# A hybrid of linear attention, feed-forward and state-space layers: passes merged four states at a time, with an interleaved copy of B

## Chip, core and metric

The kernel runs on one core of a Trainium2 chip. The metric is the device time of one execution in microseconds. All data is float32.

## What is computed

The input x has 32 sequences of 256 steps with 128 channels. Four layers follow one another, each with a residual: linear attention, a gated feed-forward layer, a state-space layer, and the same feed-forward layer again, each on the layer norm of its input. The change touches the state-space layer alone. Cut to that:

```
xc, z = split(x @ W_in);  xc = silu(causal_conv4(xc) + conv_b)     # 256 inner channels
B     = (xc @ W_xproj)[..., 16:]                                   # 16 state rows a step
delta = softplus(xc @ W_dt + b_dt);  dx = delta * xc
for each step t, channel d, state n:
    s[d,n] = exp(delta[d] * A[d,n]) * s[d,n] + dx[d] * B[n]
    y[d]   = sum_n s[d,n] * B[n] + Dp[d] * xc[d]
out = (y * silu(z)) @ W_out
```

## The kernel before

`later_layers` computes the last three layers. A unit is two sequences, 512 columns (16 units, NU). The 256 inner channels are two halves of 128 partitions; with 16 states that is 32 recurrences a unit, each one scan along the 512 columns. They are done in 16 passes k of two states (GS = 2): passes 0 to 7 are the first half's eight pairs, 8 to 15 the second half's. A pass has these steps:

- decay: ScalarE computes exp(delta * A) of each state into one of three PSUM slots (`exps`, L1319). It is one pass ahead.
- drive: dx * B for both states into one of eight slots of `states`. GpSimd does it for passes 0, 1, 4, 5, 8, 9, 12 (`drive`, L882; when, stands in POOL_PLAN), VectorE for the other nine, two passes ahead (L932).
- scan: VectorE, two instructions, in place (L944).
- read: GpSimd multiplies the states by B in place (`read`, L888), for 12 of the 16 passes; then TensorE turns and sums the product into `ps_y` (`total`, L1075, three passes later).
- Passes 0, 1, 8 and 9 are read otherwise: their four states lie interleaved by column (t, state) in a pair of slots, TensorE transposes them in four pieces (`lift`, L1092), ScalarE copies each (L1311), and TensorE multiplies by a diagonal form of B, `b_diag` (`multiply`). That form is made by four DMAs that put each B row on every fourth partition, and by a mask on GpSimd (`mask_b`, L873).

Each engine works through its own list in a fixed order, written out in one loop over u and k per engine; semaphores tie them together. GpSimd, in pass k: the drives that POOL_PLAN lists for k, the mask at k = 1, the four layer-norm operations of unit u + 2 at k = 4 (`gpsimd_rstd`), dx of unit u + 1 at k = 11 (`take_dx`, L866), and then read k. A drive waits until its slot is free (`await_slot`) and until B's chunk has landed. VectorE in pass k: `take_y` (k = 4 and 12), drive k + 2 where it is its own, scan k, statistics at k = 3.

Beside the passes of unit u the engines prepare unit u + 1 and u + 2: convolution, z, B and dt products on TensorE (`conv`, `z_matrix`, `b_matrix`, `dt_matrix`), silu, softplus and copies on ScalarE. `copy_dx` puts dx of a half in PSUM for VectorE's drives. B comes out of TensorE as 16 rows; SyncE stores them in DRAM (`spread_b`, L838) and loads them back to all 128 partitions in four chunks of four rows (L846, 1 MB each), and then the pieces of the diagonal (L850).

## Time and profile before

| | |
|---|---|
| runs shown | 1231.8, 1232.23, 1228.54 us (median 1231.8) |
| the profiled execution's own time | 1228.36 us |
| its span, first to last instruction | 1226.7 us |
| granted TensorE clock, mean | 0.957 |
| VectorE (DVE) busy | 1124.8 us, 92% |
| GpSimd (POOL) busy | 1101.9 us, 90% |
| TensorE (PE) busy | 1023.7 us, 83% |
| ScalarE (ACT) busy | 870.4 us, 71% |

Busy times are unions of an engine's instructions over the whole span. The first layer takes about the first fifth, the first feed-forward layer runs until about 350 us, the sixteen units follow, and the last feed-forward layer closes. In the rows below L882 is line 882 of the kernel; "x2" is a merged piece of two instructions, whose time is given for both together; `[1.26 <-ACT ...]` is idle time of the engine before the piece and what ended it.

### The profile page before, as it was taken

What the parts mean: (1) busy time and instruction counts of PE and PEld (TensorE: products, weight loads), DVE (VectorE), ACT (ScalarE), POOL (GpSimd) and SP (SyncE); (2) the same over time, 40 slices, a digit from 0 to 9 for tenths busy, and PEclk for the clock granted to TensorE, in tenths of its full rate; (3) what the DMA queues carried; (4) which work ended last, traced back from release to release, by engine and by line L of the source; (5) the groups of instructions that cost most, each with busy time, mean ns of one, the idle gap of its engine ahead of it and who ended that gap; (6) DMA issues with size and microseconds to landing.
All of it is one profiled execution on the core that took longest, in us unless ns stands there. A gap on an engine that the chain in (4) does not pass through costs nothing.

```text
span 1226.7 us, 19899 instructions
## 1 busy us (share of the span) xinstructions
PE 1023.7 (83%) x6336; PEld 721.3 (59%) x6336; DVE 1124.8 (92%) x1644; ACT 870.4 (71%) x1571; POOL 1101.9 (90%) x803
## 2 busy tenths in 40 slices
PE   5999999958977987888878879888788887885798
PEld 3666666746644555565655646556556565563576
DVE  4999999978759999999999999999999999999978
ACT  3444444438668788788788887888878878875685
POOL 5888888859658999999999999999999999999886
PEclk9999999979999999999899999998999999988899
DMA  5000000000033123032130330312303213030012
GB/s 191 1 1 0 0 0 0 1 0 2 1 147 147 42 106 147 1 148 98 51 147 2 147 146 2 148 50 99 147 1 148 98 51 147 2 147 1 1 44 95
DMA packets 17911, 82.99 MB, mean 68 GB/s; under 512 B 3872, under 2 KB 4640, under 8 KB 9504
## 3 DMA queue, kind: packets, MB, share of 16 engines
q1 hardware_dynamic: 17824, 81.90, 16.9%
q8 instruction: 46, 0.75, 0.2%
q14 instruction: 41, 0.34, 0.1%
HBM read 77.17 MB, written 4.72 MB: 67 GB/s over the span
## 4 chain that ended last, share of the span: by engine, by line
POOL 38%; issue 13%; PE 11%; DVE 9%; ACT 7%; POOLq 0%; DVEq 0%; ACTq 0%
POOL mamba_states L888 19%; POOL mamba_states L882 13%; DVE mamba_states L944 5%; PE mamba_ps L1009 4%; ACT mamba_ps L1319 2%; POOL mamba_dx L866 2%; PE mamba_ps L1006 1%; PE mamba_ps L672 1%; POOL mamba_b_diag L873 1%; PE mamba_ps L667 1%; PE mamba_ps L656 1%; DVE mamba_states L932 1%; DVE ffn_stats L618 1%; POOL mamba_rstd L146 1%; DVE mamba_ps L611 1%
## 5 line engine op out<-in xcount | busy, mean ns | idle before, releaser
L944 DVE TENSOR_TENSOR_SCAN mamba_states<-mamba_ps,mamba_states 128x512 f32<-128x512 f32 x512 | 587.3, 1204 | 24.3 <-ACT mamba_ps L1319 21.5
L888 POOL TENSOR_TENSOR mamba_states<-mamba_states,mamba_b_all 128x1024 f32<-128x1024 f32 x192 | 451.4, 2370 | 13.1 <-DVE mamba_states L944 13.1
L1319 ACT ACTIVATE mamba_ps<-mamba_delta,mamba_a_neg 128x510 f32<-128x510 f32 x512 | 345.3, 687 | 96.9 <-DVE mamba_states L944 96.7
L882 POOL TENSOR_TENSOR mamba_states<-mamba_dx,mamba_b_all 128x1024 f32<-128x1024 f32 x112 | 264.5, 2383 | 0.1
L1009 PE MATMUL mamba_ps<-ident,mamba_states 128*128 128x128 f32 x1536 | 222.6, 294 | 19.1 <-POOL mamba_states L888 19.0
L1009 PEld LDWEIGHTS mamba_ps<-ident,mamba_states 128*128 128x128 f32 x1536 | 186.7, 151 | 80.7 <-issue 46.2
L932 DVE TENSOR_TENSOR mamba_states<-mamba_ps,mamba_b_all 128x1024 f32<-128x1024 f32 x144 | 173.2, 1203 | 5.8 <-issue 5.8
L394 PE MATMUL att_ps_sum<-att_kv,att_triangle 128*128 128x288 f32 x512 | 142.0, 410 | 18.8 <-POOL att_kv L264 18.0
L264 POOL TENSOR_TENSOR att_kv<-att_qk,att_v_one 128x1152 f32<-128x1152 f32 x64 | 137.7, 2172 | 8.9 <-DVE att_qk L307 7.6
L1006 PE MATMUL mamba_ps<-mamba_xt,conv_w 128*128 128x512 f32 x256 | 119.9, 601 | 5.8 <-ACT mamba_z_gate L1240 5.8
L394 PEld LDWEIGHTS att_ps_sum<-att_kv,att_triangle 128*128 128x128 f32 x512 | 91.1, 190 | 50.2 <-POOL att_kv L264 21.6
L1311 ACT COPY mamba_lifted_st<-mamba_ps 128x512 f32<-128x512 f32 x128 | 74.7, 584 | 53.6 <-PE mamba_ps L1092 53.6
L1092 PE MATMUL mamba_ps<-ident,mamba_states 128*128 128x128 f32 x512 | 79.6, 279 | 32.5 <-ACT mamba_lifted_st L1311 32.5
L325 DVE TENSOR_REDUCE att_num_den<-att_prod 128x144 f32<-128x1152 f32 x64 | 91.0, 1422 | 12.2 <-ACT att_prod L488 11.1
L316 DVE TENSOR_TENSOR att_prod<-att_ps_sum,att_qk 128x576 f32<-128x576 f32 x128 | 94.4, 738 | 4.8 <-PE att_ps_sum L394 4.8
L1092 PEld LDWEIGHTS mamba_ps<-ident,mamba_states 128*128 128x128 f32 x512 | 58.7, 142 | 61.9 <-issue 59.5
L1006 PEld LDWEIGHTS mamba_ps<-mamba_xt,conv_w 128*128 128x128 f32 x256 | 45.0, 190 | 48.0 <-issue 39.5
L1115 PE MATMUL mamba_ps<-ident,mamba_y_rows 128*128 128x128 f32 x128 | 23.2, 312 | 48.2 <-ACT mamba_delta L1291 48.2
L158 ACT ACTIVATE att_xn<-x_res,att_shift,att_rstd 128x128 f32 (+1 forms) x64 | 26.3, 482 | 49.9 <-POOL att_shift L149 49.9
L1006 PE MATMUL mamba_ps<-mamba_xc,w_dt 128*128 128x512 f32 x128 | 61.6, 605 | 0.0
L683 ACT ACTIVATE mamba_b_all<-x_res,ffn_shift,ffn_rstd 128x128 f32<-128x128 f32 x128 | 52.7, 485 | 12.0 <-POOL ffn_shift L596 12.0
L1009 PE MATMUL mamba_ps<-mamba_lifted_st,mamba_b_diag 128*32 128x128 f32 x1024 | 55.2, 288 | 1.7 <-ACT mamba_lifted_st L1311 1.4
(135 smaller groups left out, 1763.5 us busy)
## 6 DMA issues: line engine op xcount, KB each, us to landing
mamba_b_all<-b_rows SPq DMA_DIRECT2D x64, 1024.0 KB, 8.1
mamba_b_diag<-b_rows SPq DMA_DIRECT2D x64, 64.0 KB, 9.8
out_x<-x_res SPq DMA_DIRECT2D x16, 256.0 KB, 2.0
x_res<-in_x SPq DMA_DIRECT2D x1, 3584.0 KB, 13.6
x_res<-in_x SPq DMA_DIRECT2D x1, 512.0 KB, 3.9
conv_w<-in_conv_w SPq DMA_DIRECT2D x1, 512.0 KB, 4.5
b_rows<-mamba_b_t SPq DMA_DIRECT2D x16, 32.0 KB, 1.6
w_in<-in_W_in SPq DMA_DIRECT2D x1, 256.0 KB, 9.9
```

What stands on the lines that cost most here:

```text
L264: nc.gpsimd.tensor_tensor(kv[:, s, t], k.broadcast_to([P, H, HE, HD]), v.broadcast_to([P, H, HE, HD]), ALU.mult).then_inc(kv_ready, 1)
L316: nc.vector.tensor_tensor(out, sums, q.unsqueeze(3).broadcast_to([P, NBK, HB, HE, HD]), ALU.mult).then_inc(prod_ready, 1)
L325: nc.vector.tensor_reduce(num_den[:, t], prod[:, t, :, :, 0:HD + t], AX_X, ALU.add).then_inc(reduced, 1)
L394: op = nc.tensor.matmul(ps_sum[:, n % 2, b, 0:BC], triangle[:], kv[:, s, t, h:h + HB].rearrange("p h e d -> p (h e d)"), start=True, stop= ...
L882: nc.gpsimd.tensor_tensor(pair(k), dx[:, u % 2, h, :].unsqueeze(1).broadcast_to([P, GS, UC]), b_all[:, u % 2, GS * j:GS * (j + 1), :], ALU ...
L888: nc.gpsimd.tensor_tensor(states[:, k % NSC], states[:, k % NSC], b_all[:, u % 2, GS * j:GS * (j + 1), :], ALU.mult).then_inc(read_out, 1)
L932: nc.vector.tensor_tensor(pair(k), ps_dx.unsqueeze(1).broadcast_to([P, GS, UC]), b_all[:, u % 2, GS * j:GS * (j + 1), :], ALU.mult).then_i ...
L944: nc.vector.tensor_tensor_scan(flat, decay[:, n % ND].rearrange("p s t -> p (s t)"), flat, 0.0, ALU.mult, ALU.add).then_inc(scanned, 1)
L1006: return nc.tensor.matmul(out, lhsT, rhs, start=start, stop=stop)
L1009: return nc.tensor.matmul(out, lhsT, rhs, start=start, stop=stop, is_transpose=turned, skip_group_check=True)
L1092: op = nc.tensor.transpose(ps_st[:, b * P:(b + 1) * P], quad(k)[:, c0:c0 + P], consts["ident"][:])
L1319: nc.scalar.activation(decay[:, n % ND, :, 1:SEQ], seqs(delta[:, u % 2, h, :])[:, :, 1:SEQ], ACT.Exp, scale=a_neg[:, h, GS * j + g:GS * j ...
```

## The change

Half of all passes (0, 1, 4, 5, 8, 9, 12, 13) get the interleaved form of `states`, from unit 1 on; unit 0 keeps the old form for passes 4, 5, 12 and 13.

- Drives: for two passes together GpSimd issues one instruction of 2048 elements. Its output and its B operand are contiguous, dx is repeated four times in the innermost dimension. Pass 13's drive goes from VectorE to GpSimd with it. POOL_PLAN puts the drives at k = 0, 6, 8 and 13 (before: 0, 1, 6, 8, 14).
- For that B's chunks 0 and 2 are loaded interleaved: a DMA within DRAM writes a copy with the four rows' elements side by side (`b_quads`), and `load_chunk` loads that one.
- Reads: passes 4, 5 and passes 12, 13 are read by one instruction each, at k = 5 and k = 13, which writes the products to a buffer `prods`, from which `total` takes them.
- The diagonal: `b_diag` is loaded from a DRAM buffer that is zero but for its diagonal, into which a DMA writes the B values one by one (`b_diagonals`). The mask on GpSimd goes.
- Layer norm of the state-space layer: only the power stays on GpSimd; VectorE gets an addition and a product of four elements (`vector_var`, `vector_shift`).
- `delta` and `dx` have one buffer for the first half and two for the second.
- Places that move: take_dx from k = 11 to 12, the first dt product from 4 to 5, the transposes of u + 2 from 11 to 12, two convolution taps from 15 to 14, copy_dx of the second half from 6 to 4.

```diff
-    POOL_DRIVES = (0, 1, 4, 5, 8, 9, 12)
-    POOL_PLAN = {0: (4,), 1: (5,), 6: (8, 9), 8: (12,), 14: (NI, NI + 1)}
+    POOL_DRIVES = (0, 1, 4, 5, 8, 9, 12, 13)
+    POOL_PLAN = {0: (4, 5,), 6: (8, 9,), 8: (12, 13,), 13: (NI, NI + 1,)}
+    MIXED = (0, 4, 8, 12)
+    MIXED_CHUNKS = tuple(k // 2 for k in MIXED if k < NJ)
...
+        def is_mixed(u, k):
+            return u > 0 and k // 2 * 2 in MIXED and k not in QUAD_OF
...
             if j in QUAD_OF:
                 eng.wait_ge(lifted, lifts_to(v, j))
+            elif is_mixed(v, j):
+                eng.wait_ge(read_out, reads_to(v, j // 2 * 2 + 1))
+            elif is_mixed(u, k):
+                eng.wait_ge(summed, reads_to(v, j // 2 * 2 + 1))
...
+            def load_chunk(u, c):
+                slot = b_all[:, u % 2, c * CN:(c + 1) * CN, :]
+                if u > 0 and c in MIXED_CHUNKS:
+                    sp.wait_ge(quad_stored[c], 16 * u)
+                    sp.dma_start(slot.rearrange("p r c -> p (r c)"),
+                                 quad_dram[u % 2, MIXED_CHUNKS.index(c)].partition_broadcast(P)).then_inc(
+                                     b_chunk[c], 16)
+                else:
+                    sp.dma_start(slot, b_dram[u % 2, c * CN:(c + 1) * CN, :].partition_broadcast(P)).then_inc(
+                        b_chunk[c], 16)
...
+                if u > 0:
+                    for c in MIXED_CHUNKS:
+                        sp.dma_start(quad_dram[u % 2, MIXED_CHUNKS.index(c)].rearrange("(t r) -> r t", r=CN),
+                                     b_dram[u % 2, c * CN:(c + 1) * CN, :],
+                                     allow_slow_non_contiguous=True).then_inc(quad_stored[c], 16)
...
-                for i, g in enumerate(GROUPS):
-                    for r in range(QN):
-                        sp.dma_start(b_diag[r:P:QN, u % 2, i, :],
-                                     b_dram[u % 2, QN * g + r, :].partition_broadcast(TB)).then_inc(diag_loaded, 16)
+                sp.dma_start(diagonal.rearrange("l (r b t) -> l r b t", r=QN, t=TB)[:, :, :, 0],
+                             b_dram[u % 2, 0:QN, :].rearrange("r (b l) -> l r b", l=TB),
+                             allow_slow_non_contiguous=True).then_inc(diag_stored, 16)
+                sp.wait_ge(diag_stored, 16 * (u + 1))
+                sp.dma_start(b_diag[:, u % 2, :],
+                             diag_dram[u % 2, 0:P * UC].rearrange("(p c) -> p c", p=P)).then_inc(diag_loaded, 16)
...
             def drive(u, k):
+                c = GS * j // CN
...
+                if k in MIXED and u > 0:
+                    rows = b_all[:, u % 2, c * CN:(c + 1) * CN, :].rearrange("p r c -> p (r c)")
+                    nc.gpsimd.tensor_tensor(quad(k).rearrange("p (t r) -> p t r", r=QN),
+                                            dx[:, half(u, h), :].unsqueeze(2).broadcast_to([P, UC, QN]),
+                                            rows.rearrange("p (t r) -> p t r", r=QN),
+                                            ALU.mult).then_inc(pool_driven, 2)
+                elif k - 1 not in MIXED or u == 0:
...
             def read(u, k):
+                if is_mixed(u, k):
+                    if k % 2 == 1:
+                        v, l = (u, k - NJ) if k >= NJ else (u - 1, k + NJ)
+                        pool.wait_ge(scanned, (u * NI + k + 1) * GS)
+                        pool.wait_ge(summed, reads_to(v, l))
+                        nc.gpsimd.tensor_tensor(prods[:].rearrange("p r t -> p t r"),
+                                                quad(k).rearrange("p (t r) -> p t r", r=QN),
+                                                rows.rearrange("p (t r) -> p t r", r=QN),
+                                                ALU.mult).then_inc(read_out, 2)
+                    return
...
+                source = prods[:, k % 2 * GS:k % 2 * GS + GS] if is_mixed(u, k) else states[:, k % NSC]
...
-                    if k == 4 and nxt:
+                    if k == 5 and nxt:
                         dt_matrix(u + 1, 0)
...
-                    if k == 6:
+                    if k == 4:
                         copy_dx(u, 1)
```

## Rows read from the trace of the kernel before

**Rows 1.** Timeline of VectorE: start, length (us), piece, idle before.
```profile
855.51 2.33 DVE L944 TENSOR_TENSOR_SCAN mamba_states<-mamba_ps,mamba_states 128x512 f32<-128x512 f32 x2
...
868.66 2.34 DVE L944 TENSOR_TENSOR_SCAN mamba_states<-mamba_ps,mamba_states 128x512 f32<-128x512 f32 x2
...
872.03 4.56 DVE L944 TENSOR_TENSOR_SCAN mamba_states<-mamba_ps,mamba_states 128x512 f32<-128x512 f32 x4
877.85 2.34 DVE L944 TENSOR_TENSOR_SCAN mamba_states<-mamba_ps,mamba_states 128x512 f32<-128x512 f32 x2 [1.26 <-ACT mamba_ps L1319]
...
881.22 2.33 DVE L944 TENSOR_TENSOR_SCAN mamba_states<-mamba_ps,mamba_states 128x512 f32<-128x512 f32 x2
...
889.05 1.20 DVE L932 TENSOR_TENSOR mamba_states<-mamba_ps,mamba_b_all 128x1024 f32<-128x1024 f32 x1
890.17 2.33 DVE L944 TENSOR_TENSOR_SCAN mamba_states<-mamba_ps,mamba_states 128x512 f32<-128x512 f32 x2
...
905.31 2.33 DVE L944 TENSOR_TENSOR_SCAN mamba_states<-mamba_ps,mamba_states 128x512 f32<-128x512 f32 x2
```

**Rows 2.** One stretch: length, busy us (instructions) per engine, clock, DMA share, GB/s.
```profile
842.70:892.50 49.80, 43.10 (x297) 29.45 (x296) 48.34 (x53) 40.81 (x68) 49.18 (x26) 0.97 0.23 91
```

**Rows 3.** Groups by form: count | busy us, mean ns | idle before, ended by.
```profile
L888 POOL TENSOR_TENSOR mamba_states<-mamba_states,mamba_b_all 128x1024 f32<-128x1024 f32 x192 | 451.4, 2370 | 13.1 <-DVE mamba_states L944 13.1
...
L882 POOL TENSOR_TENSOR mamba_states<-mamba_dx,mamba_b_all 128x1024 f32<-128x1024 f32 x112 | 264.5, 2383 | 0.1
...
L264 POOL TENSOR_TENSOR att_kv<-att_qk,att_v_one 128x1152 f32<-128x1152 f32 x64 | 137.7, 2172 | 8.9 <-DVE att_qk L307 7.6 <-issue 0.5
...
L591 POOL TENSOR_TENSOR mamba_b_all<-mamba_b_all 128x512 f32<-128x512 f32 x32 | 33.3, 1039 | 12.9 <-PE mamba_ps L656 12.9
...
L873 POOL TENSOR_TENSOR mamba_b_diag<-mamba_b_diag,mamba_same_t 128x512 f32<-128x512 f32 x16 | 20.4, 1276 | 0.0
...
L271 POOL TENSOR_TENSOR att_state<-att_total_q,att_same_head 128x144 f32<-128x144 f32 x32 | 15.7, 490 | 1.2 <-ACT att_total_q L483 1.0
...
L1300 ACT COPY mamba_ps<-mamba_dx 128x512 f32<-128x512 f32 x32 | 18.7, 583 | 1.3 <-POOL mamba_dx L866 1.3
```

**Rows 4.** Timeline of GpSimd in the same unit.
```profile
852.42 4.74 POOL L882 TENSOR_TENSOR mamba_states<-mamba_dx,mamba_b_all 128x1024 f32<-128x1024 f32 x2
...
872.29 0.20 POOL L141 TENSOR_TENSOR mamba_var_eps<-mamba_mean_var,eps 128x4 f32<-128x4 f32 x1
...
872.78 1.01 POOL L146 TENSOR_TENSOR mamba_rstd<-mamba_var_eps,neg_half 128x4 f32<-128x4 f32 x1
...
874.02 4.69 POOL L888 TENSOR_TENSOR mamba_states<-mamba_states,mamba_b_all 128x1024 f32<-128x1024 f32 x2
878.65 4.75 POOL L882 TENSOR_TENSOR mamba_states<-mamba_dx,mamba_b_all 128x1024 f32<-128x1024 f32 x2
```

**Rows 5.** Timelines of TensorE and of ScalarE.
```profile
849.96 0.60 PE L1092 MATMUL mamba_ps<-ident,mamba_states 128*128 128x128 f32 x4
...
871.03 1.98 PE L1006 MATMUL mamba_ps<-mamba_xc,w_dt 128*128 128x512 f32 x4
...
874.66 0.60 PE L1092 MATMUL mamba_ps<-ident,mamba_states 128*128 128x128 f32 x4
...
874.59 0.68 ACT L1280 ACTIVATE mamba_dt_ln1p<-mamba_ps,b_dt 128x512 f32<-128x512 f32 x1
...
877.08 0.67 ACT L1319 ACTIVATE mamba_ps<-mamba_delta,mamba_a_neg 128x510 f32<-128x510 f32 x1
```

**Rows 6.** SyncE's issues, the landing of b_all's chunks there, and the load of w_b.
```profile
871.89 0.32 SPq L838 DMA_DIRECT2D b_rows<-mamba_b_t  x1
873.48 2.02 SPq L846 DMA_DIRECT2D mamba_b_all<-b_rows  x4
...
DMA to landing us min/median/max: 4.6/8.9/11.9
...
w_b<-in_W_xproj SPq DMA_DIRECT2D x1, 16.0 KB, 5.0
```

140 lines of the change are left out of this document (84 added, 56 removed).

## The prediction

> **What bounds the kernel now.** I read the stretches of single units first, then the groups of GpSimd (POOL) and VectorE (DVE), then both engines in order of time over one unit, then what the waiting engine waited for.
>
> A unit of the joined layers takes 49.80 us: the first scan of one starts at 855.51, that of the next at 905.31 [rows 1]. In such a stretch POOL is busy 49.18 us and DVE 48.34 [rows 2]. So two engines are full at once. DVE's only idle time of size is 1.26 us before pass 7, whose decay ScalarE (ACT) delivers late [rows 1]; POOL waits 13.1 us in the whole run, all before reads that catch up with a scan [rows 3]. A saving on one of the two alone is therefore worth little, and what decides is which result is handed over last. The tightest handover: the drives of passes 8 and 9 start at 878.65 and take 4.75 us for two, so the first is there at about 881.04; DVE begins scan 8 at 881.22 [rows 1, 4]. The slack is under 0.2 us.
>
> **What the change does to POOL.** Its instruction costs follow a straight line: 490 ns for 144 elements, 1276 for 512 and 2370 for 1024 give 182 ns plus 2.14 ns an element where two different operands are streamed [rows 3]. The squaring of 512 elements, both of whose operands are one row, takes 1039 ns: 182 plus 1.67 an element. The outer product of the first layer (1152 elements, one operand repeated eight times in its innermost dimension) takes 2172: 182 plus 1.73 [rows 3].
> - Four-state drive (2048 elements, dx repeated four times innermost). The trace has none. Bounds: 182 + 2048 x 1.67 = 3.61 us, and 182 + 2048 x 2.14 = 4.56 us. It is nearest to the row with an eightfold repeat (1.73); with half the repeats I take 1.80, so 3.87 us. Before, two drives take 4.75 [rows 4]: 0.9 saved, four times a unit.
> - Four-state read (2048 elements, two different contiguous operands, results scattered 2 KB apart). Bounds: 3.61 us by the squared row's rate, and 4.9, the line's 4.56 and some 7% (seven drives of a unit, four of which scatter their results today, have a mean of 2383 ns beside 2370 of reads that don't, so scattering has cost some per cent at most). Two separate reads take 4.69 [rows 4]; less one fixed cost that is 4.51, and with a little for the scattering I take 4.57. For the forecast's own range 4.4 is the lower end.
> - Drive 13 moves to POOL: its share is in the four-state drive. The mask (1.28) goes [rows 3], and so do three operations of 0.20 each; the power (1.01) stays [rows 4].
> POOL's work per unit is then 4 x 3.83 (start to start) + 2 x 4.53 + 8 x 2.33 + dx 2.33 + 1.02 = 46.4 us instead of 49.3. It has 3 us to spare.
>
> **What it does to DVE.** One drive less: 889.05 to 890.17, 1.12 us start to start [rows 1]. Two four-element operations are added: between 0 and 0.4 us together (0.20 each on POOL [rows 4]); I take 0.10, as DVE's short operations overlap. The scans of passes 4, 5, 12 and 13 get a step of 16 bytes; passes 0, 1, 8 and 9 have it today, and their scans are as far apart (2.25 us a pass at 855.51 and 881.22) as those of pass 4 without it (868.66 to 870.91) [rows 1]: nothing. Net 1.02 us less, if nothing comes late. DVE would need 48.8 us.
>
> **What comes late.** The merge makes the order coarser exactly where the slack is under 0.2 us. Before: reads 4 and 5 run from 874.02, drives 8 and 9 from 878.65 [rows 4]. Only read 5, 2.3 us, has to lie between scan 5's end and drive 8. Scans 5 and 6 are the four from 872.03, 1.12 apart, so scan 5 ends at 874.36. After: the read of passes 4 and 5 is one instruction that can't start before scan 5 ends, and the four-state drive for 8 and 9 stands behind it on POOL and must be complete before scan 8. From the end of scan 5: 4.53 + 3.87 + 0.08 for each of two semaphores (an allowance, no row) = 8.55, say 8.5 us (own ends: 8.2 and 9.6). DVE's own way from there to scan 8, with the 1.26 us ACT wait in it, is 881.22 - 874.36 = 6.86 us [rows 1]. So scan 8 comes 1.65 us later than before (1.3 to 2.75).
> Per unit: + 1.65 - 1.02 = + 0.6 us, so a period of 50.4.
>
> Do other handovers add to it? The four-state drive for the next unit's passes 0 and 1 (now ahead of read 13) needs the last lift of passes 8 and 9, which PE starts at 849.96, 5.5 us before the next unit's scan 0 at 855.51 [rows 1, 5]; it ends 849.96 + 0.6 + 3.9 = 854.5, 1 us early, and the drives of today start at 852.42 [rows 4]. Read 12/13, reads 14, 15 and drive 4/5 (4.53 + 4.66 + 3.87 = 13.1) then end 12 us into the unit; scan 4 is due at 868.66 - 855.51 = 13.15. Reads 2, 3 and the power end at 17.5, before scan 5 ends at 18.85. Each has a us of slack or more at my prices, none at the upper bounds.
>
> **PE and ACT.** The first dt product (1.98 us at 871.03, pass 4) moves behind pass 5, the copy of dx to PSUM (0.58 [rows 3]) from pass 6 to pass 4, where it waits for drive 7. Queued behind that copy on ACT are decays 6, a lift copy and the softplus block (from 874.59); behind these is decay 7 (877.08), for which DVE waits already [rows 1, 5]. Counted from scan 0 at 855.51: drive 7 ends at 16.6, when scan 5 begins (872.03), copy dx at 17.2; decay, lift copy and decay (0.67, 0.58, 0.67) end at 19.1. On PE the dt product only changes places with work that ends before the lift at 874.66, so dt is ready there, at 19.2 to 19.3. The softplus block takes 2.49 (874.59 to 877.08), decay 7 0.67: it ends at 22.5, against 877.75 - 855.51 = 22.24 now [rows 5]. So DVE's wait before pass 7 grows from 1.26 to about 1.5 us. This lies inside the 8.5 us and costs nothing as long as scan 8 waits for POOL; if that cover goes, it costs 0.3 us a unit. The transposes and convolution taps that move by one pass on PE find it busy for 43.1 us of 49.8 [rows 2]: nothing.
>
> **The transfers.** The stored B rows are followed 1.6 us later by the loads (871.89, 873.48), the first chunk lands 4.6 us after its issue [rows 6]. In between now stand two copies of 2048 single elements each, DRAM to DRAM. The first chunk is needed by the drive at about 900.9, so there is cover for 900.9 - 873.5 - 4.6 = 22.8 us. Bounds for the copies: 1.6 us (what the store of the 32 KB of B takes) and, by the loading of w_b, 256 runs of 64 bytes in 5.0 us beside other loads, 16 times as much, 54 us, if they spread over 16 engines as that one (3.4 us over 16 runs each, 0.21 us a run, 256 runs) [rows 6]. I take them as hidden: most of the 5.0 us was other loads' time. The diagonal goes the same way, after the chunks, and is needed only 15 us into the next unit.
> The Trainium skill, "DMA: Bandwidth & Descriptors", sections "Why a DMA increments its semaphore by 16 and not by 1" and "Rules for kernel authors", speaks against this: a strided innermost dimension becomes one descriptor per element, and the number of engines follows the slowest dimension, here 4 rows, so 4 engines and not 16. No row of this trace shows a copy of that form. By that rule the cover holds only up to 22.8 us / 1024 = 22 ns an element, without it up to 89 ns.
>
> **Sum.** 15 units with merged passes x 0.6 = + 9.0 us; unit 0 has the old form with one more drive on POOL (+ 2.33 - 1.28 - 0.6 = + 0.45) and one less on DVE (- 1.02): - 0.3, between the two. The first feed-forward steps and the tail: 0. Together + 8.7 us on the profiled execution's 1228.36 (its span 1226.7 and 1.7 around it), which lies 3.4 us under the median of 1231.8. Forecast 1240 us. With the own ends of the two four-state prices, 1.3 - 1.02 and 2.75 - 1.02 a unit: + 4 to + 26, so 1236 to 1258 as this case's own range.
>
> **Rivals.**
> 1. Not slower: the four-state instructions are cheap. If a line of four B values and a repeated dx are as cheap as one row squared (1.67 an element), both cost 3.6 us and the way from scan 5 to scan 8 is 7.3 us. ACT's late decay 7 gives 6.86 + 0.3 = 7.2, so POOL still sets it. Period 49.8 + 0.5 - 1.02 = 49.3; over 15 units - 7.5, with unit 0's - 0.3: 1224. A unit changes by read + drive - 7.72 us (0.16 of semaphores less 6.86 and 1.02), so it decides from a sum under 7.5 us. For: the eightfold repeat costs 1.73. Against: the read has two different operands, and all such rows lie on the 2.14 line. Chance 0.22.
> 2. Slower: the element copies outlast their cover of 22.8 us. Every us over it delays the drive of the next unit's pass 0 by one, 15 times. At an assumed 30 ns on 4 engines the copies take 31 us: + 8 a unit, + 120, about 1350. For: 4096 separate elements, and no slack once gone. Against: the queue has nothing else to do then. Chance 0.14.
> 3. The stall at scan 8 and the drive saved cancel: within 3.7 us. It needs read plus drive of 7.5 to 8.0 us, at the lower ends of both prices. Chance 0.12.
> The forecast: 0.52.
>
> **Range.** 1221 to 1262 takes in rivals 1 and 3 and the upper price, and leaves out rival 2. Within 0.3% is 3.7 us either way, about what can be told from no change. Faster 0.24 (rival 1 and a little), same 0.13, slower 0.63.
>
> **What would show it.** Right: POOL idle 3 to 4 us a unit, over 1 of it before the four-state read of passes 4 and 5, ended by DVE's scan, most of the rest before the drive for the next unit's pass 0, which waits for the last lift; DVE waiting before pass 8 for POOL's four-state drive, near 1.3 us, beside a wait for ACT before pass 7 of 1.5; four-state drives near 3.9 us, reads near 4.6; a period of 50.4. Wrong: four-state reads under 4.1 us or drives under 3.5 (rival 1); DVE or POOL waiting for a landing of b_all (rival 2); DVE waiting before pass 0 or 4 for a drive (my slack of 1 us was not there).

## The result and the profile after

The changed kernel takes 1406.4 us (median of 4 runs, 1400.9 to 1422.2) against 1231.2 us before: a ratio of 1.141, 95% interval 1.137 to 1.146. Ratios are taken over the executions in the faster of the chip's two states; one of these four, 1422.2 us, and one of experiment 12's were in the slower. The forecast was 1240 us. The profiled execution has a span of 1399.2 us, 172.5 more than before. From the start of pass 0 of one unit to that of the next it is 57 to 64 us instead of 49.8 to 50.3, and unit 0 begins 4.0 us later.

The page of the changed kernel, its engines' busy time and its DMA packets:

```profile
PE 1067.6 (76%) x6336; PEld 759.2 (54%) x6336; DVE 1165.6 (83%) x1659; ACT 873.1 (62%) x1571; POOL 1058.4 (76%) x666
...
DMA packets 112017, 83.90 MB, mean 60 GB/s; under 512 B 97721, under 2 KB 98489, under 8 KB 103609
```

No engine is near full any more. One unit in numbers, the view by stretches, with the columns of [rows 2] (length, then busy time of PE, its weight loads, DVE, ACT and POOL, clock, DMA share, GB/s):

```profile
848.30:910.00 61.70, 44.75 (x286) 30.93 (x286) 50.93 (x54) 41.18 (x68) 45.59 (x17) 0.89 0.43 70
```

POOL is busy 45.6 us of 61.7, where it was 49.2 of 49.8 [rows 2]. The granted clock of TensorE is 0.89 here and was 0.97; over the span it is 0.899 against 0.957. DVE does one drive less and is yet busy 50.9 us, where it was 48.3: something in it got longer. The groups by form (count, busy us and mean ns, idle before it and what ended that), which answer to [rows 3]:

```profile
L954 POOL TENSOR_TENSOR mamba_states<-mamba_states,mamba_b_all 128x1024 f32<-128x1024 f32 x132 | 310.6, 2372 | 13.4 <-DVE mamba_states L1009 13.3
L931 POOL TENSOR_TENSOR mamba_states<-mamba_dx,mamba_b_all 128x2048 f32<-128x2048 f32 x60 | 231.6, 3860 | 154.6 <-DMA mamba_b_all<-b_quads 154.6
L948 POOL TENSOR_TENSOR mamba_prods<-mamba_states,mamba_b_all 128x2048 f32<-128x2048 f32 x30 | 137.2, 4573 | 61.3 <-issue 61.3
...
L169 DVE SCALAR_TENSOR_TENSOR mamba_shift<-mamba_mean_var,mamba_rstd 128x4 f32<-128x4 f32 x16 | 33.6, 2100 | 0.0
...
L156 DVE TENSOR_SCALAR mamba_var_eps<-mamba_mean_var 128x4 f32<-128x4 f32 x16 | 20.5, 1284 | 0.5
```

Three things are to be seen. The new GpSimd instructions cost what was forecast: drive 3.86 us, read 4.57. The drive waited 154.6 us for the interleaved chunks of B. And two VectorE operations of four elements each take 2.1 and 1.3 us.

The timelines of SyncE and GpSimd in one unit (start, length, piece, idle before), which answer to [rows 4, 6]:

```profile
804.71 0.32 SPq L880 DMA_DIRECT2D b_rows<-mamba_b_t  x1
806.27 14.98 SPq L884 DMA_DIRECT2D b_quads<-b_rows  x2
825.58 7.24 SPq L867 DMA_DIRECT2D mamba_b_all<-b_quads  x1
...
838.12 0.32 SPq L867 DMA_DIRECT2D mamba_b_all<-b_quads  x1
...
843.64 3.83 POOL L931 TENSOR_TENSOR mamba_states<-mamba_dx,mamba_b_all 128x2048 f32<-128x2048 f32 x1 [11.72 <-DMA mamba_b_all<-b_quads]
```

SyncE can issue the first chunk's load only when its copy is stored (825.58, 19.3 us after the copies' issue), the third chunk's at 838.12, 31.85 us after it (29.3 to 36.1 in the fifteen units). The first load has landed at 843.64, 18 us after its own issue began, where a first chunk landed 4.6 us after it before [rows 6]; 7.24 of these 18 us SyncE spent on issuing it. So chunk 0's own copy, 19.3 us, lies inside the forecast's cover of 22.8 us. It is the load that is late, while the other copy is still being stored. From the store of B to the first use it is 38.9 us.

### The profile page after: what moved, and what is told of

The parts are those of the page before. It is cut to its first block, busy times and chain, and to the rows that moved or that the text cites. A ratio compares the mean times of both kernels' runs of the same rounds, so it can differ in the third digit from the quotient of the medians.

```text
span 1399.2 us, 19943 instructions
## 1 busy us (share of the span) xinstructions
PE 1067.6 (76%) x6336; PEld 759.2 (54%) x6336; DVE 1165.6 (83%) x1659; ACT 873.1 (62%) x1571; POOL 1058.4 (76%) x666
## 2 busy tenths in 40 slices
DMA packets 112017, 83.90 MB, mean 60 GB/s; under 512 B 97721, under 2 KB 98489, under 8 KB 103609
## 4 chain that ended last, share of the span: by engine, by line
DMA 19%; PE 17%; DVE 13%; ACT 12%; issue 11%; POOL 8%; SPq 0%; POOLq 0%; DVEq 0%; ACTq 0%
DMA mamba_b_all<-b_quads 17%; DVE mamba_states L1009 8%; PE mamba_ps L1079 8%; POOL mamba_prods L948 5%; PE mamba_ps L1076 4%; ACT mamba_ps L1396 3%; ACT L1343 1%; DMA b_quads<-b_rows 1%; POOL mamba_states L931 1%; DVE mamba_states L997 1%; POOL mamba_states L954 1%; PE mamba_ps L1163 1%; ACT mamba_ps L1358 1%; ACT mamba_dt_ln1p L1356 1%; PE mamba_ps L692 1%
## 5 line engine op out<-in xcount | busy, mean ns | idle before, releaser
L931 POOL TENSOR_TENSOR mamba_states<-mamba_dx,mamba_b_all 128x2048 f32<-128x2048 f32 x60 | 231.6, 3860 | 154.6 <-DMA mamba_b_all<-b_quads 154.6
L954 POOL TENSOR_TENSOR mamba_states<-mamba_states,mamba_b_all 128x1024 f32<-128x1024 f32 x132 | 310.6, 2372 | 13.4 <-DVE mamba_states L1009 13.3
L997 DVE TENSOR_TENSOR mamba_states<-mamba_ps,mamba_b_all 128x1024 f32<-128x1024 f32 x128 | 154.2, 1204 | 97.6 <-issue 91.8
L948 POOL TENSOR_TENSOR mamba_prods<-mamba_states,mamba_b_all 128x2048 f32<-128x2048 f32 x30 | 137.2, 4573 | 61.3 <-issue 61.3
L1079 PE MATMUL mamba_ps<-ident,mamba_prods 128*128 128x128 f32 x480 | 84.0, 349 | 113.6 <-POOL mamba_prods L948 113.6
L1079 PE MATMUL mamba_ps<-ident,mamba_states 128*128 128x128 f32 x1056 | 159.8, 304 | 12.1 <-POOL mamba_states L954 12.1
L1079 PEld LDWEIGHTS mamba_ps<-ident,mamba_states 128*128 128x128 f32 x1056 | 137.4, 158 | 51.2 <-issue 36.1
L414 PE MATMUL att_ps_sum<-att_kv,att_triangle 128*128 128x288 f32 x512 | 142.0, 410 | 18.9 <-POOL att_kv L284 18.1
L1079 PEld LDWEIGHTS mamba_ps<-ident,mamba_prods 128*128 128x128 f32 x480 | 77.1, 185 | 125.2 <-POOL mamba_prods L948 117.8
L1076 PE MATMUL mamba_ps<-mamba_xt,conv_w 128*128 128x512 f32 x256 | 125.5, 633 | 3.3 <-ACT mamba_z_gate L1316 3.3
L414 PEld LDWEIGHTS att_ps_sum<-att_kv,att_triangle 128*128 128x128 f32 x512 | 91.1, 190 | 50.3 <-POOL att_kv L284 21.7
L1163 PE MATMUL mamba_ps<-ident,mamba_states 128*128 128x128 f32 x512 | 81.2, 282 | 42.7 <-ACT mamba_lifted_st L1388 42.6
L1163 PEld LDWEIGHTS mamba_ps<-ident,mamba_states 128*128 128x128 f32 x512 | 59.4, 144 | 73.2 <-issue 61.2
L1076 PEld LDWEIGHTS mamba_ps<-mamba_xt,conv_w 128*128 128x128 f32 x256 | 50.4, 209 | 56.6 <-issue 50.7
L703 ACT ACTIVATE mamba_b_all<-x_res,ffn_shift,ffn_rstd 128x128 f32<-128x128 f32 x128 | 52.6, 485 | 16.6 <-POOL ffn_shift L616 16.6
```

The costliest lines, as they stand in the source:

```text
L414: op = nc.tensor.matmul(ps_sum[:, n % 2, b, 0:BC], triangle[:], kv[:, s, t, h:h + HB].rearrange("p h e d -> p (h e d)"), start=True, stop= ...
L931: nc.gpsimd.tensor_tensor(quad(k).rearrange("p (t r) -> p t r", r=QN), dx[:, half(u, h), :].unsqueeze(2).broadcast_to([P, UC, QN]), rows.r ...
L948: nc.gpsimd.tensor_tensor(prods[:].rearrange("p r t -> p t r"), quad(k).rearrange("p (t r) -> p t r", r=QN), rows.rearrange("p (t r) -> p ...
L954: nc.gpsimd.tensor_tensor(states[:, k % NSC], states[:, k % NSC], b_all[:, u % 2, GS * j:GS * (j + 1), :], ALU.mult).then_inc(read_out, 1)
L997: nc.vector.tensor_tensor(pair(u, k), ps_dx.unsqueeze(1).broadcast_to([P, GS, UC]), b_all[:, u % 2, GS * j:GS * (j + 1), :], ALU.mult).the ...
L1076: return nc.tensor.matmul(out, lhsT, rhs, start=start, stop=stop)
```

## The experiments

All times are medians; "without copies" and the like refer to the changed kernel unless the kernel before is named. The kernel before measured 1230.1 to 1230.9 us beside them.

### 1. The copies on sixteen engines

```diff
-sp.dma_start(quad_dram[...].rearrange("(t r) -> r t", r=CN), b_dram[u % 2, c * CN:(c + 1) * CN, :], ...)
+sp.dma_start(quad_dram[...].rearrange("(t r) -> t r", r=CN),
+             b_dram[u % 2, c * CN:(c + 1) * CN, :].rearrange("r t -> t r"), ...)
```

> The changed kernel with one edit: the two interleaving copies within DRAM name the 512 columns as their outermost dimension and the 4 rows as the inner one, so the same 4096 elements can be spread over 16 DMA engines instead of 4. Theory A (the copies last because only 4 engines work on them, 1024 elements each at about 26 ns = 27 us): they now take about 7 us, lie inside their cover of 22.8 us, GpSimd no longer waits for a landing of b_all; what is left is the coarser handover at pass 8, a period of 50.4 us and 1240 us in all (1230 to 1250). Theory B (the number of elements sets the time, however many engines share them): the copies still take 27 us, the period stays near 61 us and the time near 1406 us.

Measured: 1293.3 us (ratio 1.052, 1.050 to 1.054), 113 us less. The same stretch of SyncE and GpSimd:

```profile
805.85 1.99 SPq L884 DMA_DIRECT2D b_quads<-b_rows  x2
821.38 0.33 SPq L867 DMA_DIRECT2D mamba_b_all<-b_quads  x1
...
831.21 0.32 SPq L867 DMA_DIRECT2D mamba_b_all<-b_quads  x1
...
836.58 3.85 POOL L931 TENSOR_TENSOR mamba_states<-mamba_dx,mamba_b_all 128x2048 f32<-128x2048 f32 x1 [5.07 <-DMA mamba_b_all<-b_quads]
```

Both copies are stored 25.4 us after their issue instead of 31.85. By the trace's records the completion of one such copy arrives here in 16 single steps of its semaphore; in the changed kernel only four of them come as the data land, as with 16 engines and with 4. Four times the engines saved a fifth of the time, so it isn't a price per element on one engine. That fifth, 6.5 us, is nearly all that a unit gained: 113 us over 15 units are 7.5 us each. Once the chunk is past its cover, each us counts 15 times. The measured time lies between what the two theories asked for.

### 2. No copies

```diff
-                 quad_dram[u % 2, MIXED_CHUNKS.index(c)].partition_broadcast(P))
+                 b_dram[u % 2, c * CN:(c + 1) * CN, :].rearrange("r c -> (r c)").partition_broadcast(P))
...
-sp.dma_start(quad_dram[...], b_dram[...], ...).then_inc(quad_stored[c], 16)
```

> The changed kernel without the two interleaving copies: chunks 0 and 2 are loaded from the plain rows, in the same shape and number of bytes, so the B values of the mixed passes stand in the wrong order; nothing else is left out. Theory A (the copies alone cost the 174 us): the first chunk lands 5 us after the store as before, the period is what GpSimd and VectorE make of it. With the handover from scan 5 over the four-state read (4.57) and drive (3.86) to scan 8 that is 50.4 us, 1240 us in all; were that handover no bound, VectorE's own 48.8 us would give 1216 us. Rival (the engines' new order itself is slow, and the transfers only show it): over 1300 us.

Measured: 1276.7 us (ratio 1.038, 1.036 to 1.040). So 130 us of the loss go with the copies, and 46 us are left without them; the forecast had 9 for all else, and both expectations missed. VectorE and GpSimd of this kernel, same unit:

```profile
809.24 2.94 DVE L169 SCALAR_TENSOR_TENSOR mamba_shift<-mamba_mean_var,mamba_rstd 128x4 f32<-128x4 f32 x1
...
808.30 3.87 POOL L925 TENSOR_TENSOR mamba_states<-mamba_dx,mamba_b_all 128x2048 f32<-128x2048 f32 x1
```

The four-element shift lasts from 809.24 to 812.18 and GpSimd's drive from 808.30 to 812.17: VectorE's operation ends when GpSimd's ends. Its median over the run is 2.55 us. The two shortest, 0.15 us, lie ahead of the units, where GpSimd is idle or runs an operation of four elements. The other one (L156) takes 0.17 to 4.6 us here.

### 3. The second copy behind the first two loads

```diff
 if u > 0:
-    for c in MIXED_CHUNKS:
-        <copy chunk c>
+    interleave(u, 0)
 ...
 for c in range(CHUNKS):
+    if c == 2 and u > 0:
+        interleave(u, 2)
     load_chunk(u, c)
```

> The changed kernel with the copy of chunk 2 issued after the loads of chunks 0 and 1 instead of before them; both copies still on 4 engines. Theory C (most of the delay of the first chunk is not its own copy, about 13.5 us, but the second copy that stands ahead of its load on the 4 engines): the first chunk lands near 13.5 + 5 us after the store, inside its cover, GpSimd's wait before the drive of pass 0 falls from 10 us a unit to about 0; chunk 2 lands late instead, near 35 us after the store, which is about when passes 4 and 5 of the next unit are driven. 1240 to 1290 us. Rival (each copy by itself outlasts the cover): no change, 1406 us.

Measured: 1325.7 us (ratio 1.078, two executions), 81 us less than the changed kernel with the same four engines, between theory and rival. The first chunk no longer shares its way with the second copy: its load lands 5.1 to 6.2 us after its issue in all fifteen units, where in the changed kernel it took 13.7 to 18.9. What came instead, from the waits of this kernel (us in total, times, longest):

```profile
POOL mamba_states L936 <- DMA mamba_b_all<-b_quads: 57.6, 13, 7.1
PE mamba_ps L1084 <- DMA mamba_b_diag<-b_diagonals: 52.0, 12, 9.1
...
DVE mamba_states L1002 <- DMA mamba_b_all<-b_rows: 28.7, 8, 5.2
```

The third chunk, the fourth behind it and the diagonal, last in the queue, are late in turn. The queue holds more work than the unit covers, and reordering only chooses who waits.

### 4. The two copies in the kernel before

```diff
+if u > 0:
+    for i, c in enumerate((0, 2)):
+        sp.dma_start(quad_dram[u % 2, i].rearrange("(t r) -> r t", r=CN), b_dram[...], ...)
...
+if u > 0 and c in quad_stored:
+    sp.wait_ge(quad_stored[c], 16 * u)
```

Nobody reads the copies; the loads of chunks 0 and 2 wait for them.

> The kernel before, with the two interleaving copies of the changed kernel put between the store of B and the loads, and the loads of chunks 0 and 2 waiting for them; nobody reads the copy. Engines' orders and the diagonal are the old ones. Theory A: the copies alone make the loss; the period rises from 49.8 to about 60 us, 1380 to 1410 us in all. Rival (it takes the merged passes, whose drive of the next unit's pass 0 stands a pass earlier, to feel it): under 1300 us.

Measured: 1340.1 us (ratio 1.090, 1.087 to 1.092, two executions), less than the theory's 1380 to 1410 and more than the rival's 1300. The copies, with none of the change's instructions on the engines, cost 109 us. GpSimd waits for the chunk:

```profile
POOL mamba_states L890 <- DMA mamba_b_all<-b_rows: 87.0, 15, 8.1
```

### 5. No copies, and the norm's small operations back on GpSimd

```diff
-front.gpsimd_inverse(pool, u + 2)
+front.gpsimd_rstd(pool, u + 2)
...
-front.vector_var(dve, u)
...
-front.vector_shift(dve, u + 2)
```

> Changed kernel without the two element copies (chunks 0 and 2 are loaded from the plain rows, so the mixed passes multiply by B values in the wrong order: that part of the result is left out), and with the layer norm's two four-element operations back on GpSimd, where the kernel before has them. Against the run without copies (1276.7 us) one thing changes. Theory (DVE's two small operations with operands in SBUF wait for GpSimd's running instruction, 3.5 to 4 us a unit): the period falls from 52.8 to about 50.4 us, the length of the chain scan 5, four-state read, four-state drive, scan 8 as the prediction worked it out, and the time to 1235 to 1250 us; no DVE instruction of four elements is longer than 0.5 us. Rival (the two small operations only show a wait that the chain would have had anyway): the time stays within 0.5% of 1276.7 us.

Measured: 1248.7 us (ratio 1.014, 1.012 to 1.015). The two operations cost 28 us in the kernel without copies. What is left, 17.8 us, is twice the 8.7 that the forecast had for the regrouping. VectorE and GpSimd around passes 4 to 8 of one unit:

```profile
881.22 2.34 DVE L1003 TENSOR_TENSOR_SCAN mamba_states<-mamba_ps,mamba_states 128x512 f32<-128x512 f32 x2 [0.80 <-ACT mamba_ps L1383]
...
890.64 2.34 DVE L1003 TENSOR_TENSOR_SCAN mamba_states<-mamba_ps,mamba_states 128x512 f32<-128x512 f32 x2 [1.50 <-ACT mamba_ps L1383]
...
895.46 2.34 DVE L1003 TENSOR_TENSOR_SCAN mamba_states<-mamba_ps,mamba_states 128x512 f32<-128x512 f32 x2 [1.36 <-POOL mamba_states L925]
...
887.05 4.56 POOL L942 TENSOR_TENSOR mamba_prods<-mamba_states,mamba_b_all 128x2048 f32<-128x2048 f32 x1 [1.12 <-issue]
891.57 3.86 POOL L925 TENSOR_TENSOR mamba_states<-mamba_dx,mamba_b_all 128x2048 f32<-128x2048 f32 x1
```

The read begins at 887.05, the drive behind it ends at 895.43, and scan 8 starts at 895.46: 8.4 us. VectorE waits 1.50 us before pass 7 and 1.36 before pass 8. The 0.80 before pass 4 wasn't forecast; 0.12 was there before. The period is 51.0 us on average against 49.9: 15 times 1.09 are 16.4 us. Unit 0 begins at 358.8 instead of 356.5, but it does so at 358.1 in experiment 10 too, whose later layers are the kernel before's, so that this isn't shown to be the change's. The two profiled executions differ by 22.2 us, the medians by 17.8; the last unit and the tail hold the rest.

### 6. The drive ahead of the four-state read

```diff
-POOL_PLAN = {0: (4, 5,), 6: (8, 9,), 8: (12, 13,), 13: (NI, NI + 1,)}
+POOL_PLAN = {0: (4, 5,), 5: (8, 9,), 8: (12, 13,), 13: (NI, NI + 1,)}
```

> As the run before it (no element copies, B of the mixed passes in the wrong order; the norm's operations on GpSimd), but GpSimd's four-state drive of passes 8 and 9 is written ahead of its four-state read of passes 4 and 5, so the read no longer stands between scan 5 and scan 8. Theory (that chain sets the period of 50.4 us): the period falls to 48.7 to 49.5 us, DVE's busy time and its small waits, and the time to 1212 to 1226 us, under the kernel before (1230). Rival (GpSimd's own work or the product buffer that the PE must read sets the period, not the chain): the time stays within 0.5% of the run before it.

Measured: 1273.1 us (ratio 1.034, 1.032 to 1.036), 24 us more than experiment 5; neither the theory nor the rival had it. VectorE, TensorE and ScalarE of this kernel:

```profile
921.42 2.34 DVE L1003 TENSOR_TENSOR_SCAN mamba_states<-mamba_ps,mamba_states 128x512 f32<-128x512 f32 x2 [3.23 <-ACT mamba_ps L1383]
...
914.39 3.67 PE L1066 MATMUL mamba_ps<-ident,mamba_prods 128*128 128x128 f32 x16 [5.55 <-POOL mamba_prods L942]
917.86 0.71 PE L1172 MATMUL mamba_ps<-ident,mamba_y_rows 128*128 128x128 f32 x4
...
918.61 0.59 ACT L1369 COPY mamba_y_rows<-mamba_ps 128x512 f32<-128x512 f32 x1 [3.04 <-PE mamba_ps L1172]
```

VectorE's wait before pass 8 is gone, and one of 2.8 to 3.6 us before pass 11 has come in thirteen units. The read is late by a drive, so TensorE waits 5.55 us for the products; the y rows queued behind them reach ScalarE 3 us late, and decay 11 stands behind that copy. In either order two long instructions stand between one scan and somebody who waits; the order only chooses who.

### 7. Only the norm's two operations moved, in the kernel before

```diff
-front.gpsimd_rstd(pool, u + 2)
+front.gpsimd_inverse(pool, u + 2)
...
+front.vector_var(dve, u)
...
+front.vector_shift(dve, u + 2)
```

> The kernel before with one edit: the layer norm's two four-element operations on DVE, as in the changed kernel, only the inverse root on GpSimd. Theory (each waits until GpSimd's running instruction of 1.3 to 2.4 us ends): one of them 0.3 to 2.4 us, the other 0.3 to 2.4 us, together 1.5 to 4 us a unit; DVE stands idle 1.3 us a unit ahead of pass 7 anyway, which takes up what is late before it: +1 to +3.5 us a unit, 1245 to 1280 us. Rival (the wait is only there beside four-state operations, not beside those of two states): both at 0.2 us, the time within 0.5% of 1230 us.

Measured: 1334.6 us (ratio 1.083, 1.080 to 1.087). That is 104 us for two operations of four elements, twice the upper end of what was expected (50). VectorE, then GpSimd:

```profile
780.69 9.46 DVE L169 SCALAR_TENSOR_TENSOR mamba_shift<-mamba_mean_var,mamba_rstd 128x4 f32<-128x4 f32 x1
790.07 1.21 DVE L952 TENSOR_TENSOR mamba_states<-mamba_ps,mamba_b_all 128x1024 f32<-128x1024 f32 x1
...
778.52 4.71 POOL L902 TENSOR_TENSOR mamba_states<-mamba_dx,mamba_b_all 128x1024 f32<-128x1024 f32 x2
783.19 4.63 POOL L908 TENSOR_TENSOR mamba_states<-mamba_states,mamba_b_all 128x1024 f32<-128x1024 f32 x2
787.79 2.33 POOL L902 TENSOR_TENSOR mamba_states<-mamba_dx,mamba_b_all 128x1024 f32<-128x1024 f32 x1
```

The shift waited past the end of the running drive, of another drive and of two reads, and ended at 790.15 with the fifth instruction, a drive (790.12). Behind that GpSimd stood still: its next read needs scans that VectorE had not done. So the wait isn't bounded by one instruction; with a full GpSimd it lasted until that engine itself ran out of work. The shift's line over the whole run (shortest, median, longest, ns):

```profile
L169 DVE SCALAR_TENSOR_TENSOR mamba_shift<-mamba_mean_var,mamba_rstd x16: 147/9398/9457, 306.0 to 1126.4; 128x4 f32<-128x4 f32 x16
```

Ten of 16 took 9.4 us; of the other six four took under 0.2. Two of these four lie ahead of the units. The other two lie in units and beside a busy GpSimd, at 494.20 and 958.18 us. The first, VectorE and then GpSimd:

```profile
494.20 0.18 DVE L169 SCALAR_TENSOR_TENSOR mamba_shift<-mamba_mean_var,mamba_rstd 128x4 f32<-128x4 f32 x1
...
491.94 4.77 POOL L902 TENSOR_TENSOR mamba_states<-mamba_dx,mamba_b_all 128x1024 f32<-128x1024 f32 x2
```

It began 0.17 us before the end of the first of two drives and was over at that end. The ten long ones began 0.15 to 0.21 us before the same end and missed it, so that the distance alone doesn't decide. The two units with the short shift have the old period, 49.9 us, and the ten with the long one 59.1 to 59.2: within one run the shift makes the difference. In the changed kernel the median is 2.54 us, up to the first end of a GpSimd instruction.

### 8. Only chunk 0 interleaved

```diff
-MIXED = (0, 4, 8, 12)
+MIXED = (0, 8)
-POOL_PLAN = {0: (4, 5,), 6: (8, 9,), 8: (12, 13,), 13: (NI, NI + 1,)}
+POOL_PLAN = {0: (4,), 1: (5,), 6: (8, 9), 8: (12,), 10: (13,), 14: (NI, NI + 1)}
...
-for c in range(CHUNKS):
+for c in (1, 2, 3, 0) if u > 0 else range(CHUNKS):
```

With it the copy of experiment 1, the norm of experiment 5, and the steps of TensorE, ScalarE and GpSimd at the passes where the kernel before has them.

> The changed kernel with the causes found so far taken out as far as the result allows: only chunk 0 interleaved (passes 0 and 1, 8 and 9 in four-state drives; passes 4, 5, 12 and 13 driven and read as before), its copy of 2048 elements on 16 engines, its load last of the four (chunk 0 of the next unit is wanted last, after the reads of the unit running), the norm's operations back on GpSimd, the diagonal block still written by DMA. Theory: the copy takes 12.8 us by itself and the diagonal's stores as many elements again, so SP's order of store, copy, loads 1, 2, 3, then 0 ends some 20 us later than in the kernel before; if chunk 0 has that cover the period is the kernel before's less the drive and the mask that GpSimd loses, 48.7 to 49.8 us, 1210 to 1232 us. Rival (the elements slow down all transfers issued behind them, as in the run with sixteen engines, where a wait for the chunks of 56 us was left): chunk 1 or 0 comes late, 52 to 54 us a unit, 1260 to 1300 us.

Measured: 1237.7 us (ratio 1.006, 1.004 to 1.008), between what theory and rival asked for. No wait for chunks is among the 20 longest, and the wait of 0.8 before pass 4 is 0.12 again; the period is 49.9 to 50.3 us in twelve of fifteen units. VectorE waits 0.7 to 1.3 us before pass 0 for the four-state drive, which stands behind three reads.

### 9. Experiment 7 with a pause of GpSimd

```diff
+if k == 6 and u + 2 < NU:
+    pool.wait_ge(front.shift_ready, u + 3)
```

> As the kernel of the run with only the norm's two operations moved (1334.6 us, where DVE's shift operation of four elements took 9.4 us while GpSimd ran four instructions end to end), with one wait more: GpSimd waits for that shift ahead of its read of pass 6. Theory (DVE's operation gets its turn only when GpSimd stops between two instructions): the shift is over when the GpSimd instruction that runs at its start ends, at most 2.5 us; GpSimd itself loses under 0.3 us; period from 59.1 to 51 to 53 us, 1245 to 1275 us. Rival (the operation is slow for another reason, such as the semaphore or what it reads): the shift stays at 9.4 us or the added wait makes the kernel slower still, 1330 us or more.

Measured: 1267.7 us (ratio 1.032, 1.029 to 1.035): one wait more, and the kernel is 67 us faster than that of experiment 7. VectorE, then GpSimd:

```profile
901.49 2.55 DVE L169 SCALAR_TENSOR_TENSOR mamba_shift<-mamba_mean_var,mamba_rstd 128x4 f32<-128x4 f32 x1
...
899.26 4.77 POOL L902 TENSOR_TENSOR mamba_states<-mamba_dx,mamba_b_all 128x1024 f32<-128x1024 f32 x2
904.12 4.69 POOL L908 TENSOR_TENSOR mamba_states<-mamba_states,mamba_b_all 128x1024 f32<-128x1024 f32 x2
```

The shift is over at 904.04, when the second drive is (904.03), and never takes over 2.55 us; GpSimd loses 0.09 us. The other operation (L156), for which GpSimd makes no pause, took 5.4 us once.

### 10. Single transfers by themselves

The kernel before, with transfers of one form each on SyncE's queue while it is idle in the attention layer, each waited for before the next is issued.

> The kernel before with single transfers added on SP's queue in the attention layer, where it is idle, each waited for before the next is issued; they write scratch memory. 2048 single elements with four rows outermost (the changed kernel's copy) twice, the same with columns outermost (16 engines), 1024 elements with columns outermost, 2048 elements in groups of four 256 bytes apart, 512 runs of 16 bytes, the same 8 KB in four rows, 512 elements into SBUF, 16 rows from SBUF, a broadcast of 8 KB to 128 partitions alone, and the same broadcast issued behind a copy of 2048 elements. Theory A (a price for each element on its engine, some 30 ns): rows outermost 15 to 16 us, columns outermost 4 to 5 us, half of them 3 us. Theory B (the stores of single elements share one limit, about 6 us per 1000 whatever the engines): 12 to 16 us for both forms of 2048, 6 to 8 us for 1024, 3 to 5 us for 512 runs of 16 bytes and for the 512 elements into SBUF about 2 to 3 us, and the 8 KB in four rows 2 us. Theory C (it is that neighbouring elements are stored in the same 64 bytes): the groups 256 bytes apart come out at half or less of the neighbouring ones. The broadcast alone 4 to 9 us; behind the copy it ends only when the copy does, 14 to 20 us.

The timeline of SyncE (one execution); the time of a transfer is the distance from its issue to the next one's:

```profile
15.95 0.77 SPq L251 DMA_DIRECT2D probe<-in_x  x1
34.79 0.61 SPq L252 DMA_DIRECT2D probe<-in_x  x1
52.34 0.61 SPq L254 DMA_DIRECT2D probe<-in_x  x1
68.72 0.58 SPq L256 DMA_DIRECT2D probe<-in_x  x1
79.51 0.58 SPq L258 DMA_DIRECT2D probe_far<-in_x  x1
91.79 0.69 SPq L260 DMA_DIRECT2D probe<-in_x  x1
96.09 0.63 SPq L263 DMA_DIRECT2D probe<-in_x  x1
98.12 0.64 SPq L265 DMA_DIRECT2D probe_line<-in_x  x1
100.63 0.36 SPq L268 DMA_DIRECT2D probe<-probe_line  x1
102.04 0.40 SPq L270 DMA_DIRECT2D probe_wide<-in_x  x1
109.93 0.58 SPq L272 DMA_DIRECT2D probe<-in_x  x1
```

| line | form | us |
|---|---|---|
| L251 | 2048 elements, 4 rows outermost, while the last weights still load | 18.8 |
| L252 | the same again | 17.6 |
| L254 | 2048 elements, columns outermost | 16.4 |
| L256 | 1024 elements, columns outermost | 10.8 |
| L258 | 2048 elements, groups of four 256 bytes apart | 12.3 |
| L260 | 512 runs of 16 bytes | 4.3 |
| L263 | the same 8 KB in 4 rows | 2.0 |
| L265 | 512 elements into SBUF | 2.5 |
| L270 | 8 KB to all 128 partitions | 7.9 |

Theory A (a price on one engine) falls: with columns outermost it asked for 4 to 5 us and 16.4 came. Theory B holds in kind: the elements share one limit, some 7 to 9 ns each beyond the 2.0 us of the whole rows; but 1024 elements took 10.8 us where it had 6 to 8. Theory C falls too: 256 bytes apart they cost three quarters, not half. A run of 16 bytes costs hardly more than an element ((4.3 - 2.0) / 512 = 4.5 ns), so 8 KB in runs of four elements take a quarter of the time of single ones. The interleaving itself takes its neighbours from four rows and can't be cut into such runs as it is. An element that lands in SBUF instead of DRAM costs about 1 ns by an estimate: 0.5 us above the whole rows for 512. The last transfer, a broadcast issued right behind a copy, has no next issue. By the trace's DMA records its packets begin 5.6 us after the copy's issue and end 21.1 us after it; those of the broadcast alone end after 7.5. So it isn't held back until the copy is over, but slowed beside it, to longer than the expected 14 to 20 us.

### 11. Experiment 8 with the next unit's drive one read earlier

```diff
-POOL_PLAN = {..., 10: (13,), 14: (NI, NI + 1)}
+POOL_PLAN = {..., 10: (13,), 13: (NI, NI + 1)}
```

> The run with only chunk 0 interleaved (1237.7 us), with GpSimd's four-state drive of the next unit's passes 0 and 1 one read earlier. There DVE waited for it 0.9 us a unit ahead of scan 0, and 1.26 us for ACT ahead of a scan in the middle. Theory (it comes late because three reads stand ahead of it): the wait of 0.9 us goes, period 49.0 to 49.3 us, 1222 to 1230 us. Rival (the slot that it writes is not free earlier, or the read behind it is late for the PE instead, as when the drive was put ahead of the four-state read): the period stays at 49.9 us or grows, 1236 to 1260 us.

Measured: 1223.7 us (1219.2 to 1227.0), ratio 0.9956, 0.9938 to 0.9973: faster than the kernel before by 0.4%, a small gain, but with no overlap of the two kernels' executions. SyncE and GpSimd:

```profile
768.59 0.32 SPq L880 DMA_DIRECT2D b_rows<-mamba_b_t  x1
770.17 0.54 SPq L884 DMA_DIRECT2D b_quads<-b_rows  x1
...
785.26 0.32 SPq L867 DMA_DIRECT2D mamba_b_all<-b_quads  x1
...
796.56 3.87 POOL L931 TENSOR_TENSOR mamba_states<-mamba_dx,mamba_b_all 128x2048 f32<-128x2048 f32 x1
```

One copy is stored 15.1 us after its issue, and the chunk's load lands just in time for the drive 28.0 us after the store of B. In this unit the drive waits for nothing; in seven of the fifteen it waits for the chunk, 6.5 us together and 1.5 at most. So one chunk fits, but with no cover left. The period is 48.9 us in the best units and up to 50.0 in others.

### 12. The changed kernel with the norm's operations back, copies kept

The edit of experiment 5 alone.

> The changed kernel with both element copies and with the norm's two operations back on GpSimd; nothing else. Without the copies that edit was worth 28.0 us (1276.7 to 1248.7). If the two causes add up: 1406.4 less 28 = 1378 us, 1365 to 1390. If the copies, once they are late, hide the other cause (DVE's small operations wait while DVE would wait for the chunks anyway): 1395 to 1410 us. If the pause in GpSimd's work that late chunks make already lets DVE through, the same.

Measured: 1411.6 us (1402.0 to 1429.3; ratio 1.147, 1.142 to 1.153), no gain on 1406.4. The 28 us of experiment 5 are hidden: the time that VectorE no longer loses to GpSimd, GpSimd spends waiting for the chunk.

```profile
POOL mamba_states L931 <- DMA mamba_b_all<-b_quads: 170.1, 15, 13.3
```

Before that edit it was 154.6 us in 15 times; the wait grew by 15.5 us.

## Why the prediction was wrong

Put together, in one order, from the kernel before: the regrouping + 17.8 us (1248.7), the two small VectorE operations + 28.0 (1276.7), the copies with sixteen engines + 16.6 (1293.3), and with four + 113.1 (1406.4). The parts don't add in every order (experiment 12): with the copies there, the two small operations cost nothing.

By its own steps:

- **Four-state drive 3.87 us**: 3.860. **Four-state read 4.57**: 4.573. Rival 1, cheap four-state instructions, falls with them, and so does rival 3.
- **Handover from scan 5 to scan 8, 8.5 us**: 8.4 in experiment 5. The waits that this was to leave, 1.5 before pass 7 and 1.3 before pass 8, were 1.50 and 1.36 to 1.39 in nearly all units there. No handover to which the prediction gave a us of slack or more shows a wait of VectorE for GpSimd there.
- **Steps moved by one pass on TensorE and ScalarE, "nothing"**: ScalarE's decay for pass 4 comes late, by 0.7 to 1.1 us in eight units of experiment 5 and by the old 0.12 in four, and VectorE waits 0.12 more before pass 11. The period is 51.0 us, not 50.4; fifteen times that difference is about what lies between 1240 and 1248.7. With the old positions the wait is 0.12 (experiment 8). But that kernel also reads passes 12 and 13 apart again, so the moved steps as the cause are likely and not shown by themselves. That TensorE was busy for 43.1 us of 49.8 [rows 2] said nothing on who waits for the step that now comes first.
- **Two four-element operations on VectorE, 0.10 us**: the failed step of the small half. They were priced by what they do, not by what they may wait for. They take 0.8 to 1.6 and 2.54 us in the changed kernel, since they wait for the GpSimd instruction that is running. The upper bound of 0.4 was taken from the same operations on GpSimd [rows 4], where this wait can't show. The Trainium skill, "SBUF — State Buffer", section "Who interferes with whom", would have called for another bound: an operation of VectorE with two SBUF inputs contends with a GpSimd instruction that reads SBUF, and of an operation in a mode that takes both ports it says that whoever issues first has the shared pair for the whole instruction, while the other blocks fully. The traces agree as to the first instruction (2.54 us). Where the page has the pair held for one instruction, the 9.4 us of experiment 7 differ: there four boundaries between GpSimd's instructions went by. The measurement decides.
- **Transfers hidden in a cover of 22.8 us**: the failed step of the large half. The copies took 31.85 us where they were taken as hidden. Rival 2 (chance 0.14) had the cause and its sign, POOL's wait for a landing, and, with its assumed 30 ns, 31 us of copies and 8 us a unit; measured are 31.85 us and 8.6 us a unit against the kernel without copies ((1406.4 - 1276.7) / 15). That its numbers came so near is partly luck. It added 4.6 us for the load to both copies. But the drive needs only chunk 0, whose copy was stored after 19.3 us, and the load then took 18 us, not 4.6: 37.4 us from the copies' issue to the drive where the cover with its 4.6 was 27.4. The term that was mis-sized is as much this load, slowed beside the second copy, as the copies.
- **Why the cover was believed**: the bounds were 1.6 and 54 us, and the value was chosen by an argument (the load of w_b had other loads beside it), not by the nearer row. The row of small runs [rows 6] gave 54 us after its fixed part was taken off, and even half of it is past the cover. A bound that far on the wrong side of the cover deserved more than 0.14.
- **The rule of four engines**, which the prediction set beside this from the Trainium skill, "DMA: Bandwidth & Descriptors", section "Rules for kernel authors": the part on one descriptor for each element agrees (97721 packets under 512 bytes, 3872 before), and so does the number of four (experiment 1). The number of engines, from which the prediction drew 22 or 89 ns as the point of failure, mattered little by itself: 25.4 against 31.85 us for the two copies, 16.4 against 17.6 for one.
- **Direction**: slower, as said with 0.63, but for the most part not for the reason given: of the 175 us the coarser handover and the moved steps make 18. The range of 1221 to 1262 had left out exactly the rival that came.

What stays open: which resource makes the elements' stores slow (engines and neighbourhood are ruled out as its main part, not the rest), and why VectorE's operation passes at the first boundary between two GpSimd instructions in one kernel and at the fifth in another, or in two units of one kernel. Two SBUF inputs aren't needed to be held up: the addition (L156) reads one tensor in SBUF and a constant, and took 0.8 to 1.6 us beside GpSimd and up to 5.4. The drives and scans, which read PSUM and SBUF, show no such lengths (1.20 and 1.20 us in the kernels looked at). No experiment sets TensorE's clock by itself. It fell wherever the period grew; in the unit of experiment 7 with a short shift at 958 us it was 0.93, and the period the old 49.9 us.

## What to carry to other kernels

- Before a copy element by element is put behind a store that feeds a queue, work out count times a few ns for the whole of it, whatever its engines, add the load behind it, slowed while such copies run, and compare that with the time from the store to the first use. Here it was 7 to 9 ns an element and 28 us from store to use: one chunk just fitted (experiment 11), two did not. Past the cover every us counts once a unit. Runs of 16 bytes took a quarter.
- A tiny VectorE operation on SBUF isn't small beside a full GpSimd: it can cost what GpSimd is in the middle of, and in experiment 7 what came up to its next pause. Leave it on GpSimd (experiment 5), or let GpSimd wait for it (experiment 9). Feeding it from PSUM wasn't tried.
- Merging two instructions of a full engine saves its fixed cost and makes each handover coarser by one instruction. Where the slack is 0.2 us, the saving (POOL's 49.2 us a unit became 45.6, the mask and the norm's operations included) is lost at the handover. What paid, in experiment 11, were merged drives for passes that are read by matmuls and not by GpSimd, together with the mask and one VectorE drive less; the shares of these weren't measured apart.

## What the hardware showed that was not expected

- A VectorE operation of four elements held up for 9.4 us by a busy GpSimd, past four ends of its instructions, and 2.55 us at most once GpSimd made a pause of 0.09 us; in two units of the same kernel, beside the same drive, 0.17 and 0.18 us.
- 2048 stores of 4 bytes to DRAM: 16.4 us with columns outermost, 17.6 with four rows outermost; 512 of 16 bytes 4.3 us.
- A load of a chunk issued while such stores are under way lands 18 us after its issue (825.58 to 843.64), where 4.6 us were usual [rows 6].
